# Moving a pair's split of sums and two tiles' spike counts later in VectorE's order, in a fused attention and spiking feed-forward kernel

## What was changed

Two lists of due times and one delay are changed. No instruction is added or taken away; the orders of TensorE, GpSimd and the DMA queue stay as they are.

```diff
                 def body(b, parity, first, last):
-                    tasks = [(0, 42), (1, 50)]
+                    tasks = [(0, 46), (1, 55)]
...
-                        (37.3, spikes, (b, 0, (0, 1))), (39.4, spikes, (b, 0, (2, 3, 4))), (45.3, gate, (b, 0)),
+                        (41.3, spikes, (b, 0, (0, 1))), (44.6, spikes, (b, 0, (2, 3, 4))), (49.3, gate, (b, 0)),
...
                             if which % 2:
-                                wait_for = 2.9 if unit == 1 else 0.6
+                                wait_for = {1: 2.9, 3: 7.4 if not last else 3.0}.get(unit, 0.6)
```

More of the change, by code:

```diff
@@ L1122, in body @@
                     tasks += [(usual(at), task, args) for at, task, args in (
-                        (37.3, spikes, (b, 0, (0, 1))), (39.4, spikes, (b, 0, (2, 3, 4))), (45.3, gate, (b, 0)),
-                        (41.3, spikes, (b, 1, (0, 1))), (45.6, spikes, (b, 1, (2, 3, 4))), (52.5, gate, (b, 1)),
-                        (50.6, combine, (b, 0)), (53.0, combine, (b, 1)))]
+                        (41.3, spikes, (b, 0, (0, 1))), (44.6, spikes, (b, 0, (2, 3, 4))), (49.3, gate, (b, 0)),
+                        (51.2, spikes, (b, 1, (0, 1))), (52.4, spikes, (b, 1, (2, 3, 4))), (57.0, gate, (b, 1)),
+                        (50.6, combine, (b, 0)), (57.6, combine, (b, 1)))]
                     if last:
```

## The program it belongs to

```python
def reference(x, Wq, Wp, bp, W_fc, W_proj):        # x: 16 x 1024 x 256
    xn = layernorm(x)
    # attention, 16 heads of 16; keys and values are the queries
    q = einsum('bnhd,hed->bnhe', xn_heads, Wq)
    attn = softmax(einsum('bnhe,bmhe->bhnm', q, q) / 16 ** -0.5)
    s = einsum('bhnm,bmhe->bnhe', attn, q).reshape(B, N, D) @ Wp.T + bp
    # feed-forward, 1024 hidden, then five steps of a spiking neuron
    y = square(relu(xn @ W_fc.T)) @ W_proj.T
    mem = 0; count = 0
    for _ in range(5):
        mem = 0.9 * mem + y - (mem > 1); count += mem > 1
    return x + s * silu(count / 5)
```

## The kernel as it stood

| | |
|---|---|
| median of 3 runs | 2570.59 us (2568.12 to 2570.78) |
| the profiled execution's own time | 2568.32 us |
| its span, first to last instruction | 2566.5 us |
| TensorE matmuls busy | 2481.9 us, 97% |
| ScalarE busy | 2062.2 us, 80% |
| VectorE busy | 1520.2 us, 59% |
| GpSimd busy | 728.1 us, 28% |
| TensorE clock granted, mean | 0.988 |

### One profiled run, no edit

How to read it: one execution, slowest core, us unless ns; L and a number is a source line. 1 busy time by engine, 2 the same in 40 slices (tenths; PEclk the granted TensorE clock), 3 DMA queues, 4 the chain that set the end, 5 groups by cost and what they waited for, 6 DMA issues and landing times.

```text
span 2566.5 us, 63760 instructions
## 1 busy us (share of the span) xinstructions
PE 2481.9 (97%) x23484; PEld 873.1 (34%) x23484; DVE 1520.2 (59%) x2573; ACT 2062.2 (80%) x2129; POOL 728.1 (28%) x681
## 2 busy tenths in 40 slices
PE   5999999999999999999999999999999999999997
PEld 2333333332333333333332333323333233333333
DVE  5547555476554666546666555755547655466573
ACT  3898887887878888788787888878788787887886
POOL 5123331233312233222332222333123331223420
PEclk8999999999999999999999999999999999999999
DMA  3021120211102011120111202112021110201200
GB/s 122 30 70 33 50 67 18 78 41 43 59 25 79 33 45 57 34 85 18 54 48 38 81 18 72 31 47 70 18 75 44 43 60 20 82 34 43 76 18 27
DMA packets 61487, 127.36 MB, mean 50 GB/s; under 512 B 15873, under 2 KB 17154, under 8 KB 58754
## 3 DMA queue, kind: packets, MB, share of 16 engines
q1 hardware_dynamic: 61186, 123.25, 15.4%
HBM read 89.11 MB, written 34.08 MB: 48 GB/s over the span
## 4 chain that ended last, share of the span: by engine, by line
PE 82%; DVE 12%; issue 4%; SPq 1%; DMA 0%; DVEq 0%; POOL 0%; ACT 0%; POOLq 0%
PE acc L639 34%; PE scores L665 19%; PE aux L565 14%; PE aux L556 9%; PE aux L571 2%; DVE r L939 2%; DVE acc_t L991 2%; DVE cnt L957 2%; PE aux L547 2%; PE aux L613 2%; DVE acc_t L989 1%; DVE h_t L945 1%; DVE acc_t L970 1%; DVE res L1000 1%; SPq L462 1%
## 5 line engine op out<-in xcount | busy, mean ns | idle before, releaser
L829 ACT ACTIVATE e<-scores 128x1024 f32<-128x1024 f32 x2048 | 2022.6, 1022 | 443.4 <-PE scores L665 436.8
L639 PE MATMUL acc<-e,v_ones 128*32 128x512 f32 x8192 | 1098.1, 608 | 2.6 <-DVE acc_t L970 1.8
L665 PE MATMUL scores<-query_stack,key_stack 49*128 49x512 f16 x4096 | 800.4, 385 | 2.9 <-ACT e L829 2.7
L665 PEld LDWEIGHTS scores<-query_stack,key_stack 49*128 49x128 f16 x4096 | 207.5, 93 | 964.0 <-ACT e L829 705.4
L565 PE MATMUL aux<-w_proj,h_t 64*128 64x256 f16 x6144 | 460.3, 269 | 6.1 <-issue 6.1
L556 PE MATMUL aux<-xn_t,w_fc 64*128 64x512 f16 x2976 | 448.5, 377 | 5.8 <-DVE h_t L945 5.0
L565 PEld LDWEIGHTS aux<-w_proj,h_t 64*128 64x128 f16 x6144 | 334.2, 94 | 89.6 <-issue 7.0
L1205 POOL TENSOR_TENSOR r_squared<-r 128x512 f32<-128x512 f32 x256 | 268.2, 1048 | 340.1 <-DVE r L939 319.7
L1208 POOL TENSOR_TENSOR h_t<-r_squared,h_t 128x512 f16<-128x512 f32 x256 | 308.8, 1206 | 39.6 <-POOL r_squared L1205 3.6
L970 DVE STREAM_TRANSPOSE acc_t<-acc 128x512 f32<-128x512 f32 x128 | 91.1, 712 | 346.6 <-PE acc L639 346.6
L639 PEld LDWEIGHTS acc<-e,v_ones 128*32 128x32 f32 x8192 | 162.3, 108 | 354.3 <-issue 293.8
(11 more groups left out here) (74 smaller groups left out, 1048.3 us busy)
## 6 DMA issues: line engine op xcount, KB each, us to landing
key_stack<-q_scratch SPq DMA_DIRECT2D x384, 64.0 KB
query_stack<-q_scratch SPq DMA_DIRECT2D x384, 64.0 KB
x_tok<-x SPq DMA_DIRECT2D x16, 1024.0 KB, 4.9
x_out<-x SPq DMA_DIRECT2D x32, 512.0 KB, 3.6
out<-x_out SPq DMA_DIRECT2D x32, 512.0 KB, 2.7
q_scratch<-q_hi SPq DMA_DIRECT2D x32, 256.0 KB
q_scratch<-q_lo SPq DMA_DIRECT2D x32, 256.0 KB
query_stack<-c_scratch SPq DMA_DIRECT2D x128, 4.0 KB
```

Of the source, the lines that this page charges most:

```text
L639: ins = nc.tensor.matmul(acc[STRIP * n:STRIP * (n + 1), :], v_ones[:, j, G * g + n, :], e[:, tile, n % 2, :], start=j == 0, stop=j == TT - 1)
L665: return nc.tensor.matmul(bank, key_stack[base:base + 49, at, j * P:(j + 1) * P], query_stack[base:base + 49, at, half * HALF:(half + 1) * ...
L829: nc.scalar.activation(e[:, tile % NE, :, :], scores[tile % 2][:, :, :], ACT.Exp, scale=4.0 if exact else SCORE_SCALE).then_inc(s.exp_done, 1)
```

## Forecast, written ahead of the run

TensorE was taken to bound the kernel, busy 2481.9 of 2566.5 us. The terms, 2568.3 - 44.7 + 20.7 + 5.3 = 2549.6 us, with the median 2.3 us higher, gave 2552 us, range 2534 to 2568.

## Timing with the edit

The kernel now needs 0.9% less time.

The changed kernel takes 2546.24 us (median, 2545.5 to 2548.52), the kernel before in the same measurements 2569.98 us (2567.16 to 2571.06). The ratio is 0.991, 95% interval 0.9897 to 0.9923: 23.7 us faster. The forecast was 2552 us with a range of 2534 to 2568. The profiled execution took 2546.57 us, its span is 2544.7 us, against 2568.32 and 2566.5 before: 21.8 us less.

What follows compares the result with a forecast made beforehand.

Steps and rivals of the forecast that it cites:

- The stall of Q 3: Slot 38: Q 3 waits 1.98 us for FC 10's `h_t`; gone in 14 batches, 27.7 us won.
- its lowered clock: Behind Q 3's wait, matmuls at 1.2 GHz cost 1.60 us more; gone in ten batches, 16.0 us won.
- The late `take_sums`: Slot 44: values start 1.3 us late, C 1 another 0.15 to 0.2; 1.48 us a batch, 20.7 us paid.
- The step that chose this price: From `h_t` through split and turn, 4.12 us taken from the row where GpSimd's square runs alongside; with GpSimd idle, 2.41 us.
- No lowered clock behind the new stall: Slot 44: the values' wait was taken not to drop the clock; rival that it does, 2568 us, 20%.
- The first batch: The split lands behind FC 14 and PROJ 0 waits for `res`, 3.7 us; with lowered clock 5.3 us paid.
- it gets the 1.6 us as well: First batch, behind PROJ 0's 3.7 us wait: the clock drops too, at 1.6 us, making 5.3 us.
- What costs nothing: Moved counts, gate, combine, tanh and stores were to cost no time; at worst 0.2 us a batch ahead of unit 5's `take_sums`.
- the pile-up goes on to PROJ 0: Rival, 6%: VectorE work behind late `take_sums` delays `c_rows` 1 for slot 46; 4.1 us a batch, 2588 us.
- The rule of idle gaps: Backs the 4% rival that the lowered clock is not the stall's doing and stays, about 2566 us.
- the forecast of 18.7: Net gain in us over the profiled execution: 44.7 won, less 20.7 for late `take_sums` and 5.3 in the first batch.
- The chances: Whole-kernel outcomes: faster by more than 0.2% 78%, within 0.2% 15%, slower 7%; own case 55%, 2547 to 2558 us.

Runs made afterwards that it cites:

- one count less: Kernel before the change, with one of the two counts ahead of FC 10 moved behind Q 3; 2554.72 us against 2569.28.
- the clean batch: Loop batch of the changed kernel with the split's two instructions behind FC 9, its two transposes behind FC 11, first and last batch at old delay; 2520.53 us.
- the counts alone: Kernel before the change, with only the due times of counts, gates, combines and tanh moved, the split's delay kept; 2532.92 us, ratio 0.9851.
- the split alone: Kernel before the change, with only the split of pair 1 moved, counts, gates and tanh as before; 2555.85 us against 2570.55.
- the first batch kept: Changed kernel, but its first batch keeps the old delay of the split; 2538.56 us, ratio 0.9873 to the kernel before.

## Review

### Why the prediction was right, point by point

**The stall of Q 3 goes, with its lowered clock: right.** 14 x 1.98 and 10 x 1.60 us were the two largest terms. The idle is gone from the list of waits, and the run with one count less shows the clock's part by itself, 14.6 us at equal idle, against 16.0. Against the clean batch of 153.6 us, the batch before lost 157.03 - 153.62 = 3.4 us, where my terms give 3.1.

**What was left out: the wait for `q_lo`.** Most of these 0.3 us are a term that my sum did not have. FC 12 opens `aux1` in slot 38 just ahead of Q 3, and waited 0.22 us for `q_split` 2, held up by the same split. The run with the counts alone keeps that wait; the changed kernel has lost it. It is 14 x 0.22 = 3.1 us.

**The late `take_sums`: right, slightly dear.** I took 1.3 + 0.15 to 0.2 us; the rows show 1.08 and 1.18 by turns and up to 0.32 at C 1, and the batch is 155.03 - 153.62 = 1.4 us longer than the clean one, against 1.48. Split and turn took 4.22 us from `h_t` to `c_row`, for 4.12; `c_row` held VectorE for 0.57 us only, for 0.7. The step that chose this price was the row with GpSimd at work, and L991 took 1.63 us in its new place, not the 0.69 us that it takes with GpSimd idle.

**No lowered clock behind the new stall: right.** I had 1.98 us, which dropped it in ten of 14, and 1.01 us, which did not. One stall of 1.01 us was thin ground; the trace held a better row, which I did not use: the wait of 1.75 us in the last batch, with no drop behind it. The runs narrow it: 1.25 us in 14 batches and 1.6 to 1.7 us in 13, no drop; 2.70 us, a drop in all 14.

**The first batch: stall right, clock mis-sized.** 3.73 us for 3.7. The term "it gets the 1.6 us as well" failed: 2.78 us. That is not for the stall's length: the 4.26 us in the same place, with the split alone, cost 1.62 us, and the equal stalls of 2.70 us cost 1.6 and 2.7 us by turns. What chooses between the two prices is open.

**What costs nothing.** In the loop batches PROJ 0 in slot 46 is not in TensorE's waits, nor is ScalarE's tanh, as forecast. VectorE does wait for the tanh now, 83.5 us ahead of the gates (L962) for 2.3 before, but no wait of TensorE shows it.

**The rivals.** That the pile-up goes on to PROJ 0 did not come about: the three counts took 3.25 us, slowed as feared, and `c_rows` 1 still came in time. The rule of idle gaps (the Trainium skill, TensorE: Matmul & The Clock Gate, HAM oscillation) was set against the trace already; the run with one count less confirms the trace. Cutting 1.98 us into 1.25 and 0.76 gives the clock back.

**The numbers.** By the profiles: 13 batches of 2.0 us less give 26.1; the first loop batch, whose stall of 1.98 us had not dropped the clock and whose new waits are 0.2 and 0.3 us, some 1.7; the last batch's 1.01 us wait is gone, 1.0; the first batch costs 3.73 + 2.78 = 6.5. That is 22.3 us against 21.8 measured. Two things that this sum lacks nearly cancel: the changed kernel's profiled execution reached the first batch 1.3 us sooner, and up to slot 38 of the last batch it then lost 1.8 us, of which 1.2 are the lowered clock behind the score tile. Whether the change has a part in that is open: the same wait lasted 1.96 us with the counts alone and 2.16 us with the first batch kept, with a drop each, and 1.76 to 1.88 us without a drop in the five other runs. Against the forecast of 18.7, the missed wait and the smaller price add 4.8 and the first batch's clock takes 1.2. The chances, added up by their own terms, are 16% within 0.2% and 6% slower, not 15% and 7%.

### What to carry to other kernels

When one engine's order is fixed, ask of each task when its result is wanted next, and not only where the stall is. The counts were wanted late and could go; the split is wanted before the next `take_sums`, and pushing it against that end brought back 1.4 of the 3.4 us. Two orders met both ends: the block cut at its joint into 2.2 and 1.3 us, and the block whole behind FC 11, with the counts out of its way behind `take_sums`. They came out the same, so it is the place that counts and not the cut. And a due time that isn't scaled with its stretch, as in the first batch, should be checked in each variant of the loop.

### What the runs showed of the hardware

The price of a TensorE stall was not proportional to its length. Stalls of 0.57, 1.25 and 1.7 us cost their own length, and the clock stayed at 2.4 GHz; of 14 stalls of 1.98 us, ten were followed by matmuls at 1.2 GHz, and all 14 of 2.70 us were. In the last batch, one wait in one place had a drop behind it at 1.90, 1.96 and 2.16 us and none at 1.75 to 1.88 us in six traces; that is no threshold, for four of the 14 stalls of 1.98 us kept the clock.

What a drop cost did not go by the length either. It was 1.5 to 1.6 us behind 1.98 us, 1.6 and 2.7 us by turns behind 2.70 us, 2.78 us behind 3.73 us, and 1.62 us behind 4.26 us. Two stalls of 1.25 and 0.76 us, ten microseconds apart, were 14.6 us cheaper over the kernel than 14 single ones of 1.98. Why four of the 14 kept the clock, every fourth one, and what chooses between the two prices is open; no run was made for it.
